# Middle features on the partitions in the dense part of a graph layer, four node blocks per pass

## The edit

The first layer exchanges its operands: the weights are the stationary operand and the turned rows move, so that the middle features come out on the partitions and the nodes along the row. Four blocks go through together (25 blocks: six passes of four and one of one block), so that a first-layer matmul still moves 512 columns. The second layer takes its stationary operand straight from `hT`. The transposes of the middle rows, `h` and VectorE's bias sum are gone; ScalarE's Relu adds the bias, which is now loaded as one value per partition and feature group. The rows, their turned copies and the results get second buffers, and all loops of the stage are written out.

```diff
@@ -1375,93 +1375,106 @@
 
         with phase() as ctx:
             sem = lambda n: new_sem(f"sage_{n}")
-            s_w, s_dve, s_in, s_tp, s_tc, s_m1, s_h, s_th, s_ht, s_m2, s_z, s_st = (sem(n) for n in (
-                "w", "dve", "in", "tp", "tc", "m1", "h", "th", "ht", "m2", "z", "st"))
-            B1 = sb(ctx, "sage_B1", [P, HID])
+            s_w, s_dve, s_in, s_tp, s_tc, s_m1, s_ht, s_m2, s_z, s_st = (sem(n) for n in (
+                "w", "dve", "in", "tp", "tc", "m1", "ht", "m2", "z", "st"))
+            FOUR = 4
+            parts = [range(a, min(a + FOUR, NB)) for a in range(0, NB, FOUR)]
+            B1 = sb(ctx, "sage_B1", [P, HID // P])
             B2 = sb(ctx, "sage_B2", [P, D])
-            mx = sb(ctx, "sage_mx", [P, 2, D])
-            mxT = sb(ctx, "sage_mxT", [P, 4, P])
-            h = sb(ctx, "sage_h", [P, HID])
-            hT = sb(ctx, "sage_hT", [P, 4, P])
-            z = sb(ctx, "sage_z", [P, D])
+            mx = sb(ctx, "sage_mx", [P, 2, 2, D])
+            mxT = sb(ctx, "sage_mxT", [P, 2, 4, FOUR * P])
+            hT = sb(ctx, "sage_hT", [P, HID // P, FOUR * P])
+            z = sb(ctx, "sage_z", [P, 2, D])
             accv = acc[:, 0:NB * AW].rearrange("p (t a) -> p t a", a=AW)
+            s_store = [sem(f"store{b}") for b in range(2)]
             block = ctx.enter_context(nc.Block())
 
             @block.sync
             def _(sp):
-                sp.dma_start(B1[:, :], g_b1l.partition_broadcast(P)).then_inc(s_w, 16)
+                sp.dma_start(B1[:, :], g_b1l.rearrange("(j p) -> p j", p=P), allow_slow_non_contiguous=True).then_inc(s_w, 16)
                 sp.dma_start(B2[:, :], g_b2l.partition_broadcast(P)).then_inc(s_w, 16)
-                with sp.Fori(0, NB) as t:
+                for t in range(NB):
                     sp.wait_ge(s_z, t * 2 + 1)
-                    sp.dma_start(tab[2][ds(t * P, P), :], z[:, :]).then_inc(s_st, 16)
-                sp.wait_ge(s_st, NB * 16)
+                    sp.dma_start(tab[2][t * P:(t + 1) * P, :], z[:, t % 2, :]).then_inc(s_store[t % 2], 16)
+                sp.wait_ge(s_store[0], 16 * (NB + 1) // 2)
+                sp.wait_ge(s_store[1], 16 * (NB // 2))
 
             @block.tensor
             def _(pe):
 
                 def turn_rows(t):
                     pe.wait_ge(s_in, t * 2 + 2)
-                    at_least(pe, s_tc, t)
+                    at_least(pe, s_tc, t - 1)
                     for q in range(4):
-                        mm = pe.transpose(banks[0][:, q * P:(q + 1) * P],
-                                          mx[:, q // 2, (q % 2) * P:(q % 2 + 1) * P], ident[:, :])
+                        mm = pe.transpose(banks[t % 2][:, q * P:(q + 1) * P],
+                                          mx[:, t % 2, q // 2, (q % 2) * P:(q % 2 + 1) * P], ident[:, :])
                     mm.then_inc(s_tp, 1)
 
-                def first_layer(t):
-                    pe.wait_ge(s_tc, t + 1)
-                    at_least(pe, s_h, t)
+                def first_layer(g, j):
+                    n = len(parts[g]) * P
+                    if j == 0:
+                        pe.wait_ge(s_tc, parts[g][-1] + 1)
+                    at_least(pe, s_ht, (g - 1) * 4 + j + 1)
                     for q in range(4):
-                        mm = pe.matmul(banks[1][:, :], mxT[:, q, :], W1[:, q, :], start=(q == 0), stop=(q == 3))
+                        mm = pe.matmul(banks[2 + j][:, 0:n], W1[:, q, j * P:(j + 1) * P], mxT[:, g % 2, q, 0:n],
+                                       start=(q == 0), stop=(q == 3))
                     mm.then_inc(s_m1, 1)
 
-                def turn_hidden(t):
-                    pe.wait_ge(s_h, t + 1)
-                    at_least(pe, s_ht, t)
+                def second_layer(g, t):
+                    pe.wait_ge(s_ht, g * 4 + 4)
+                    at_least(pe, s_z, (t - 1) * 2)
+                    a = (t - parts[g][0]) * P
                     for q in range(4):
-                        mm = pe.transpose(banks[2][:, q * P:(q + 1) * P], h[:, q * P:(q + 1) * P], ident[:, :])
-                    mm.then_inc(s_th, 1)
-
-                def second_layer(t):
-                    pe.wait_ge(s_ht, t + 1)
-                    at_least(pe, s_z, t * 2)
-                    for q in range(4):
-                        mm = pe.matmul(banks[3][:, :], hT[:, q, :], W2[:, q, :], start=(q == 0), stop=(q == 3))
+                        mm = pe.matmul(banks[6 + t % 2][:, :], hT[:, q, a:a + P], W2[:, q, :],
+                                       start=(q == 0), stop=(q == 3))
                     mm.then_inc(s_m2, 1)
 
-
-                turn_rows(0)
-                first_layer(0)
-                turn_rows(1)
-                turn_hidden(0)
-                with pe.Fori(1, NB - 1) as t:
-                    first_layer(t)
-                    turn_rows(t + 1)
-                    second_layer(t - 1)
-                    turn_hidden(t)
-                first_layer(NB - 1)
-                second_layer(NB - 2)
-                turn_hidden(NB - 1)
-                second_layer(NB - 1)
+                for t in parts[0]:
+                    turn_rows(t)
+                for g in range(len(parts)):
+                    first_layer(g, 0)
+                    if g > 0:
+                        for t in parts[g - 1]:
+                            second_layer(g - 1, t)
+                    ahead = list(parts[g + 1]) if g + 1 < len(parts) else []
+                    for j in range(1, 4):
+                        first_layer(g, j)
+                        if ahead:
+                            turn_rows(ahead.pop(0))
+                    for t in ahead:
+                        turn_rows(t)
+                for t in parts[-1]:
+                    second_layer(len(parts) - 1, t)
 
             @block.scalar
             def _(act):
+                act.wait_ge(s_w, 32)
+
                 def copy_rows(t):
+                    g, b = divmod(t, FOUR)
                     act.wait_ge(s_tp, t + 1)
-                    at_least(act, s_m1, t)
-                    act.activation(mxT[:, :, :].rearrange("p k n -> p (k n)"), banks[0][:, :], ACT.Copy).then_inc(s_tc, 1)
-
-                def relu(t):
-                    act.wait_ge(s_th, t + 1)
-                    at_least(act, s_m2, t)
-                    act.activation(hT[:, :, :].rearrange("p k n -> p (k n)"), banks[2][:, :], ACT.Relu).then_inc(s_ht, 1)
-
-                copy_rows(0)
-                copy_rows(1)
-                relu(0)
-                with act.Fori(1, NB - 1) as t:
-                    copy_rows(t + 1)
-                    relu(t)
-                relu(NB - 1)
+                    at_least(act, s_m1, (g - 1) * 4)
+                    act.activation(mxT[:, g % 2, :, b * P:(b + 1) * P],
+                                   banks[t % 2][:, :].rearrange("p (q n) -> p q n", q=4), ACT.Copy).then_inc(s_tc, 1)
+
+                def relu(g, j):
+                    n = len(parts[g]) * P
+                    act.wait_ge(s_m1, g * 4 + j + 1)
+                    at_least(act, s_m2, parts[g][0])
+                    act.activation(hT[:, j, 0:n], banks[2 + j][:, 0:n], ACT.Relu, bias=B1[:, j:j + 1])\
+                        .then_inc(s_ht, 1)
+
+                for t in parts[0]:
+                    copy_rows(t)
+                for g in range(len(parts)):
+                    relu(g, 0)
+                    ahead = list(parts[g + 1]) if g + 1 < len(parts) else []
+                    for j in range(1, 4):
+                        relu(g, j)
+                        if ahead:
+                            copy_rows(ahead.pop(0))
+                    for t in ahead:
+                        copy_rows(t)
 
             @block.vector
             def _(dve):
@@ -1471,38 +1484,28 @@
                 ch.link(dve.reciprocal(inv_cnt[:, :], inv_cnt[:, :]))
 
                 def rows_in(t):
-                    at_least(dve, s_tp, t)
-                    dve.tensor_scalar(mx[:, 0, :], acc[:, ds(t * AW, D)], inv_cnt[:, ds(t, 1)], None, ALU.mult)\
+                    at_least(dve, s_tp, t - 1)
+                    dve.tensor_scalar(mx[:, t % 2, 0, :], acc[:, t * AW:t * AW + D], inv_cnt[:, t:t + 1], None, ALU.mult)\
                         .then_inc(s_in, 1)
-                    dve.tensor_scalar(mx[:, 1, :], rows(resid, t), stats[:, ds(t, 1), 0], stats[:, ds(t, 1), 1],
+                    dve.tensor_scalar(mx[:, t % 2, 1, :], rows(resid, t), stats[:, t:t + 1, 0], stats[:, t:t + 1, 1],
                                       ALU.subtract, ALU.mult).then_inc(s_in, 1)
 
-                def hidden(t):
-                    dve.wait_ge(s_m1, t + 1)
-                    at_least(dve, s_th, t)
-                    dve.tensor_tensor(h[:, :], banks[1][:, :], B1[:, :], ALU.add).then_inc(s_h, 1)
-
                 def results(t):
+                    dve.wait_ge(s_in, 2 * (t + 1))
                     ch.link(dve.tensor_tensor(rows(resid, t), rows(resid, t), B2[:, :], ALU.add))
```

(30 more changed lines are left out.)

## The program it belongs to

```python
def sage_conv(x, edge_index, Wl, bl, Wr):
    src, dst = (edge_index[0], edge_index[1])
    msg = x[src]
    agg = jax.ops.segment_sum(msg, dst, num_segments=N_NODES)
    cnt = jax.ops.segment_sum(jnp.ones((edge_index.shape[1],), x.dtype), dst, num_segments=N_NODES)
    agg = agg / jnp.maximum(cnt, 1.0)[:, None]
    return agg @ Wl.T + bl + x @ Wr.T
h = sage_conv(x, edge_index, W1l, b1l, W1r)     # 256 -> 512
h = jax.nn.relu(h)
out = sage_conv(h, edge_index, W2l, b2l, W2r)   # 512 -> 256
...
x = x + _L1_gnn_ref(_layernorm(x, axis=-1), edge_index, ...)
```

## The kernel as it stood

| what | value |
|---|---|
| time, median of 3 runs (lowest to highest) | 3548.63 us (3547.31 to 3549.36) |
| the profiled execution's own time | 3547.2 us |
| span of the profiled execution | 3545.4 us |
| busy over the span: TensorE (PE) | 66% |
| VectorE (DVE) | 49% |
| ScalarE (ACT) | 23% |
| GpSimd (POOL) | 58% |

### Profiler output for the unedited kernel

How to read it: one execution, slowest core, us unless ns; L and a number is a source line. 1 busy time by engine, 2 the same in 40 slices (tenths; PEclk the granted TensorE clock), 3 DMA queues, 4 the chain that set the end, 5 groups by cost and what they waited for, 6 DMA issues and landing times. The chain is left out here.

```text
span 3545.4 us, 67144 instructions
## 1 busy us (share of the span) xinstructions
PE 2335.3 (66%) x7794; PEld 1530.2 (43%) x7795; DVE 1732.2 (49%) x4767; ACT 827.4 (23%) x3031; POOL 2056.7 (58%) x2127
## 2 busy tenths in 40 slices
PE   3898655555566999960455565699555555559980
PEld 1454333333364666640333343344333333356650
DVE  8778555555452222215455555432555555643338
ACT  1344333333220222210122222111222222112220
POOL 3777477777476777765677777100777777004430
PEclk9999877777766999985777867899777778559995
DMA  1100234433112111102544434100333333022223
GB/s 53 38 2 2 67 126 127 147 124 124 55 39 79 32 33 33 32 24 77 164 124 127 124 113 124 30 18 18 106 113 102 101 114 101 26 106 64 63 56 109
DMA packets 133071, 276.12 MB, mean 78 GB/s; under 512 B 47505, under 2 KB 77819, under 8 KB 129542
## 3 DMA queue, kind: packets, MB, share of 16 engines
q0 software_dynamic: 91360, 195.35, 18.9%
q1 hardware_dynamic: 34918, 73.22, 5.9%
q10 hardware_dynamic: 6720, 6.77, 0.6%
HBM read 238.12 MB, written 37.08 MB: 78 GB/s over the span
## 5 line engine op out<-in xcount | busy, mean ns | idle before, releaser
L631 POOL DMA_INDIRECT seg_table_G<-table,wbuf x1248 | 1183.5, 948 | 751.6 <-DMA wbuf<-records 288.4
L727 PE MATMUL bank<-seg_table_G,seg_table_hot 128*128 x2640 | 982.4, 537 | 882.8 <-SPq L617 430.5
L727 PEld LDWEIGHTS bank<-seg_table_G,seg_table_hot 128*128 128x128 f32 x2640 | 650.5, 266 | 1214.8 <-issue 1068.5
L672 DVE TENSOR_TENSOR wbuf<-wbuf,bank 128x256 f32 (+1 forms) x1320 | 557.9, 423 | 311.1 <-PE bank L727 282.9
L709 ACT ACTIVATE seg_table_wl<-wbuf,minus 128x1 f32 x1320 | 375.1, 294 | 917.6 <-DVE seg_table_hot L665 544.9
L197 POOL DMA_INDIRECT records<-rec,pos_dst x416 | 405.7, 975 | 126.9 <-issue 126.9
L665 DVE TENSOR_SCALAR seg_table_hot<-iota_row,seg_table_wl 128x128 f32<-128x128 f32 x880 | 266.7, 304 | 336.6 <-issue 247.2
L1101 ACT ACTIVATE ff_hT<-bank,ff_b 128x128 f32<-128x128 f32 x704 | 194.5, 377 | 641.7 <-PE bank L1060 641.7
L1068 PE MATMUL bank<-wbuf,ff_hT 128*128 x1408 | 324.6, 380 | 7.3 <-ACT ff_hT L1101 3.5
L1050 PE MATMUL bank<-wbuf,ff_xT 128*128 x704 | 327.6, 601 | 1.9 <-DVE ff_xT L1114 0.7
L356 PE MATMUL bank<-wbuf 128*128 128x416 f32 x800 | 291.6, 525 | 51.9 <-ACT wbuf L322 50.6
(11 more groups left out here) (233 smaller groups left out, 1844.7 us busy)
## 6 DMA issues: line engine op xcount, KB each, us to landing
seg_table_G<-table,wbuf POOLq DMA_INDIRECT x1248
wbuf<-in_m_w SPq DMA_DIRECT2D x8, 2048.0 KB
wbuf<-in_m_w SPq DMA_DIRECT2D x16, 1024.0 KB
slots_y<-ff_y SPq DMA_DIRECT2D x56, 128.0 KB
records<-rec,pos_dst POOLq DMA_INDIRECT x416, 2.1
table<-wbuf SPq DMA_DIRECT2D x2, 3200.0 KB
tokens_x<-wbuf ACTq DMA_DIRECT2D x10, 640.0 KB
cb_Y<-tokens_y SPq DMA_DIRECT2D x5, 1280.0 KB, 6.4
```

Source lines behind the costliest of these rows:

```text
L631: pool.indirect_dma_start(G[:, a:a + D], None, table[:, :], bass.IndirectOffsetOnAxis(recs[:, t + 1, 0:1].bitcast(i32), 0))\
L672: dve.tensor_tensor(a, a, banks[b][:, 0:WIDE], ALU.add).then_inc(s_acc, 1)
L727: pe.matmul(banks[b][:, 0:WIDE], hot[:, b, :], G[:, ds(at[j], WIDE)], start=True, stop=True)\
```

## Expected

The prediction took TensorE to bound the kernel where the change acts; its terms, -10.8 + 6 + 1.3 + 1.5 + 1, summed to -1 us, giving 3547.5 us with a range from 3542 to 3554 us.

## On the chip

Change in run time: -0.16%.

The changed kernel takes 3542.01 us (median of 20 runs, 3538.03 to 3546.05), the kernel before in the same comparison 3547.76 us (median of 20 runs, 3543.88 to 3551.26). The ratio is 0.9984, with a 95% interval from 0.9977 to 0.9991: 5.75 us or 0.16% faster, between 0.09% and 0.23%.

A forecast was written before the change was run, and what follows sets the result against it.

The forecast's parts named there:

- middle transposes gone from a TensorE that never waits: On TensorE, on the path that sets the stage's end: 25 x 0.43 us of middle-row transposes removed, -10.8 us.
- borders between passes, five of them: At five of six pass borders the next first layer waits for ScalarE's two copies, 1.1 to 1.2 us each, 6 us.
- four blocks turned before the first matmul: At the stage's start: four blocks turned instead of one, estimated 1.3 us of added idle time beyond the transposes themselves.
- bias loaded in 512 pieces of 4 bytes: Bias load: 32 pieces per engine at 65 ns per packet take 2 us, perhaps 1.5 us more than before.
- last pass with matmuls of 128 columns: In the last pass, a single block: matmuls of 128 columns may not hide the weight loads, about 1 us.
- TensorE bounds the stage: From 2290 to 2470 us TensorE is busy for all 180 us at full granted clock, so it bounds the kernel there.
- the matmuls save nothing: On TensorE: the matmuls of 512 columns stay as many as they were, so they save nothing.
- The slower outcome that the forecast named: Straight-line code and scattered bias load stall the start several microseconds more, borders cost 2 us or more: about 3557 us; slower's chance 0.11.

## Looking back

### Why the forecast had the right mechanism and the wrong size

The cause of the gain: in this stage TensorE was busy without a gap, and the change took the four transposes of middle rows per node block off it, 25 x 0.436 = 10.9 us (eight transposes in a row take 0.87 us). With all else of the change kept, four transposes per block put back, which nothing reads, made the changed kernel's stage 11.4 us longer and the program slower than before (ratio 1.0017, interval 1.0008 to 1.0026). Leaving out three of the four in the kernel before, with nothing else changed, shortened the stage by 7.4 us, although its first matmuls, at a lower granted clock, happened to cost 0.5 us more. The cause of what was lost again: about half of the gain, 5.7 us, was given back at the borders between passes of four blocks, where the next first layer waits for ScalarE's copies of blocks that were turned just before it. With those transposes moved forward by one matmul group the stage became 6.1 us shorter than in the changed kernel and the program took 0.997 of before (0.9959 to 0.9981), instead of the change's 0.9984 (0.9977 to 0.9991).

The forecast was 1.1 us faster than the 3548.63 us known then, with a range from 3542 to 3554 us; the measured 3542.01 us lies at the very edge of it, inside by 0.01 us, which is chance, and the gain of 5.75 us over the kernel before in the same comparison (3547.76 us, 0.9 us under the time known earlier; interval about 3.2 to 8.2) was larger than forecast. Term by term, by the starts of instructions in the two traces:

| step of the forecast | forecast, us | measured, us |
|---|---|---|
| middle transposes gone from a TensorE that never waits | -10.8 | -10.9 |
| borders between passes, five of them | +6 | +5.7 (1.14 each) |
| four blocks turned before the first matmul | +1.3 | +1.5 |
| bias loaded in 512 pieces of 4 bytes | +1.5 | -0.3 |
| last pass with matmuls of 128 columns | +1 | +0.3 |
| waits for the middle features at the first and last block | none | -1.0 with the stage's end |
| sum | -1 | -4.7; by the stage's ends -4.70 |

- That TensorE bounds the stage and that the matmuls save nothing: right. In the stretch from 2290 to 2470 us TensorE was busy for 180.00 of 180 us before. With the changed operand order eight matmul records of 512 columns still take 3.44 us (2291.92 to 2295.35 us), as they did.
- The wait at each border: right in place, cause and size (forecast 1.1 to 1.2 us, measured 1.14). Five of the six borders have it; the sixth, ahead of the single block, doesn't. The wait ended with ScalarE's copy in the trace, and went away when the transposes and copies came earlier.
- The start: right in size, though the forecast gave no working for its 1.3 us. From VectorE's first operation to the first matmul of the first layer it is 5.89 us instead of 3.11, and three blocks' transposes, 1.3 us of that, only moved there. The slower outcome that the forecast named, with a stall of several microseconds by the straight-line code at the start and borders of 2 us or more, did not come (1.5 us at the start, 1.14 at a border).
- The bias load: this step failed. The forecast took the mean of 65 ns per packet, from a stretch whose packets were mostly 1 and 2 KB, for pieces of 4 bytes, and set only 0.5 us against them for the 256 KB of copies to all partitions that they replace. With the small pieces all packets in this stretch average 17.6 ns (3.7% of 16 x 20 us, over 672), and VectorE starts 3.48 us after the first issue instead of 3.77. The other three traces give 3.53 and 3.64 us with the small pieces and 3.59 us with the copies: the pieces cost no extra time that shows, and the 0.3 us of gain is no larger than the scatter between traces.
- The last pass: this step failed too; the 1 us had no row behind it. The last 24 of its 32 matmul records of 128 columns start 0.112 us apart, from 2465.38 us on, against 0.107 us for a quarter of a record of 512 columns, 0.1 us in all. The first eight, and the 32 records of the second layer behind them (13.84 us from 2451.54 us, against 13.73 in the other passes), cost another 0.2 us. Each weight load takes 193 ns, and the loads hide all the same, as they overlap one another. The Trainium skill, "TensorE: Matmul & The Clock Gate", in the section "Architectural detail: the array is 16× 32×32, not 1× 128×128", says that TensorE can pull weight loads ahead of matmuls in flight; the trace agrees, with 0.112 us per record against 193 ns per load.
- Left out of the sum: in the kernel before, the wait for the first block's bias sum cost TensorE 0.57 us (1.44 us from 2286.34 to 2287.78 us, where two sets of four transposes take 0.87), and the wait for the last block's Relu 0.85 us. Now there is no wait of the first kind and 0.62 us of the second, and the stage's end, from the last block's second layer on, is 0.16 us shorter. These are small, and they point the same way as the two failed steps; together they make the forecast's sum 3.7 us too high against the stage's -4.70 us.

These are TensorE's lines of the kernel before at the first and the last block:

```profile
2286.34 0.60 PE L1406 MATMUL bank<-ident,sage_mx 128*128 128x128 f32 x4
2287.29 0.66 PE L1421 MATMUL bank<-ident,sage_h 128*128 128x128 f32 x4 [0.35 <-DVE sage_h L1483]
2287.78 3.60 PE L1414 MATMUL bank<-wbuf,sage_mxT 128*128 128x512 f32 x8
...
2472.79 0.60 PE L1421 MATMUL bank<-ident,sage_h 128*128 128x128 f32 x4
2474.07 3.70 PE L1428 MATMUL bank<-wbuf,sage_hT 128*128 128x512 f32 x8 [0.69 <-ACT sage_hT L1456]
```

The lines behind the last pass are the groups of first-layer matmuls and weight loads of the changed kernel from 2465.4 to 2468.0 us (busy us, mean ns): 23 loads of 193 ns would take 4.4 us one after another, and the engine was busy with them for 2.6 us.

```profile
L1419 PE MATMUL bank<-sage_mxT,wbuf 128*128 128x128 f32 x24 | 2.8, 276 | 0.0
L1419 PEld LDWEIGHTS bank<-sage_mxT,wbuf 128*128 128x128 f32 x23 | 2.6, 193 | 0.2 <-issue 0.2
```

### What to carry to other kernels

Where the trace shows an engine busy without a gap, work taken off it is worth its spacing from start to start, and work taken off the engines that wait for it is worth little: the bias sum that left VectorE, 692 ns per block, saved TensorE a wait of 0.57 us at the first block alone. When blocks are gathered into passes, look at the border between passes: whatever the first operation of the next pass reads must be ready while the current pass still has work to issue, here by turning the blocks one matmul group earlier. Price a DMA's small pieces from pieces of that size or give both bounds, and subtract what the removed transfer cost.

### What the runs showed of the hardware

- Four 128 x 128 transposes of float32 in a stream cost TensorE 0.436 us, 0.109 us each, though the record of each one shows 273 ns. The Trainium skill, "TensorE: Matmul & The Clock Gate", section "Part 4: PE-mode transpose", gives about 275 ns for one of bf16 in a kernel; the records here, of float32, agree with that as a duration, but in a stream the cost by starts is 0.109 us. Both experiments on the number of transposes bear that out: three left out took 0.32 us off each block's turn, and four put back added 0.43 to 0.44 us per block.
- At the stage's start, after 6.2 to 7.1 us without a matmul, the first-layer matmuls of the changed kernel began at a granted clock of 0.50 (2282.36 to 2286.20 us, the 1.2 GHz level) and went on at 1.00 (from 2286.70 us, the 2.4 GHz level). The first eight matmul records took 5.62 us before and 5.69 us after, against 3.44 us later. Over the five traces this varied from about 5.2 to 6.1 us, which is worth remembering when stage times that differ by half a microsecond are compared.
